# Token shift moved into the fetching transfers, and one projection moved ahead of two W2 products

## The chip, the cores and the metric

The kernel runs on one NeuronCore of a Trainium2 chip. The metric is device time in microseconds (us) of one execution, as the median of several runs. The engines are TensorE (PE; its weight loads are listed as PEld), VectorE (DVE), ScalarE (ACT), GpSimd (POOL) and SyncE (SP), which here only starts transfers.

## What is computed

The input x is 16 sequences of 512 tokens with 128 features. A retention block with decay comes first, and then two layers (DEPTH = 2) of this form, cut to what matters:

```
def _layer(x, wqkv, qs, ksc, wo, lg, lb, w1, b1, w2, b2):
    h = shift_token(x)             # features 64..127 come from the token before; token 0 gets zeros
    q, k, v = split(h @ wqkv, 3)   # 8 heads of 64
    q = l2norm(q) * qs; k = l2norm(k) * ksc
    q, k = rotary_xpos(q, k)
    o = local_attention(q, k, v)   # windows of 64 tokens: a query sees its own window and the one before
    x = x + o @ wo
    h = layernorm(shift_token(x)) * lg + lb
    a, g = split(h @ w1 + b1, 2)
    return x + (a * gelu(g)) @ w2 + b2
```

A layer norm and a residual sum end the kernel.

## The kernel before

Tokens lie on the 128 partitions. A sequence is 4 tiles of 128 tokens (slots 0 to 3), so a layer's attention has 64 tiles, which run through a software pipeline. In one step of the loop each engine works on several tiles: PE projects q and k of the tile before (`b`), multiplies P with V for the tile four back (`o`), transposes q and k of the tile two back (`d`), projects v of `b`, transposes the first half of P for the tile three back (`h`), writes masks and scores of `d`, transposes P's second half and multiplies by wo. Nothing schedules this: each engine runs its own hand-written program in order, and semaphores carry every dependence.

Tiles come in pairs. In a step of an even slot ("pair step" below) PE also transposes x of two tiles from `xpair` (L1684), ahead of masks and scores. That needs `v_in`, since the transposes write bank 2, where the v projection stood until ACT evicted it to `va` (L778). ACT then evicts the transposed x to `hT` (L787, L788), and DVE makes the low-order part (L1294). The token shift is made here: `hT` has 513 columns, the upper 64 partitions are written one column further right than the lower 64, and so both ACT and DVE need two instructions of 64 partitions each.

Masks are matmuls of an identity with a mask tile into banks 3 (even heads) and 4 (odd heads). In slot 0 of a sequence's scores (which fall in the pair step of slot 2) they use all 128 rows of the array (L1617); in the others each uses 64 rows (L1619), one the lower and one the upper half. Scores (L1627) follow.

SP fetches `xpair` with one transfer of 128 x 1 KB (L421), two tiles ahead, behind the transfers that copy `va` to its neighbour windows in `vb` (L427, L429).

After the attention of a layer its feed-forward part (FFN) runs by sequences: three W1 products of a sequence (L1730), GELU on ACT (L904) into `gl`, the gating on DVE into `u` (L1365), the W2 product (L1750) and the addition to x (L1373). W1 products use the PSUM banks `W1_BANKS = ((3, 4), (5, 6), (0, 2))`. At the end of layer 0's FFN the first steps of layer 1's attention are woven in: `beside(k)` runs step k behind the FFN step of sequence index 16 + k. Step 1 holds the first projection of layer 1, which writes banks 0, 1 and 2.

Of the kernel before, what the change touches and what calls it, by code (L numbers as in the profile page):

```python
# [202 lines left out]
def build(nc, x, wr, br, wqkv, qks, wo, lgb, w1, b1, w2, ident, shift, decay, ret_cols, ident2, rot, mask, out):  # L203
    with ExitStack() as ctx:
# [3 lines left out]
        def sem(name):  # L208
# [42 lines left out]
        hT = sb("hT", [P, 2, SEQ + 1])  # L251
# [50 lines left out]

        ps = ctx.enter_context(nc.psum_tensor("ps", [P, 8, 512], F32))
# [33 lines left out]
            "f_const", "f_diff", "f_sum", "f_sq", "f_read", "f_sq2", "f_v", "f_veps", "f_lnd", "f_seed", "f_y", "mom_read"))  # L337
        late_sum, late_scaled = sem("late_sum"), sem("late_scaled")
# [15 lines left out]
        FOLD = NT - 3  # L354

# [44 lines left out]
        def _(sp):  # L400
# [14 lines left out]
            for l in range(DEPTH):  # L415
                sp.wait_ge(stream, SEQS * l + 1)

                def fetch(t):

                    if t.opens_pair():  # L420
                        nc.sync.dma_start(xpair[:, t.slot // 2], xf[:, bass.ds(t.n, 2), :]).then_inc(xpair_in[t.slot // 2], 16)  # L421

                def step(t):
                    if t.there():

                        sp.wait_ge(v_in, t.done())
# [9 lines left out]
                fetch(Tile(l, 0, 0))  # L436
                tile_steps(sp, l, 0, NT, step)
# [16 lines left out]
        def _(pool):  # L454
            for i, (part, value) in enumerate((
                (hT[:, :, 0:1], 0.0),
                (vb[0:WIN, 0], 0.0),
                (u[96:P, CH - 1, :], 1.0),
                (eps_s[:, :], EPS),
                (stats[:, :, :, :], 0.0),  # L460
                (r_st[:, :, :, 1:5], 0.0),
                (r_st[:, :, :, 0:1], -0.5),
                (r_nb[:, :, 0:TILES, 1:2], 1.0),
                (r_nb[:, :, TILES:3 * TILES, 1:2], 0.0),
                (var[:, :, :], 1.0),
                (eps_t[:, :], EPS),
                (minus_half[:, :], -0.5),
                (minus_half8[:, :], -0.5),
                (minus_one[:, :], -1.0),
                (ss[:, :, 1:2], 1e-24),  # L470
                (root[:, :, 4:5], -0.5),
                (step_s[:, :, 1:2], 1.5),
            )):
                nc.gpsimd.memset(part, value).then_inc(setup_done, 1)
                pool.wait_ge(setup_done, i + 1)
# [203 lines left out]
        def _(act):  # L679
# [100 lines left out]
            def exponents(t):  # L780
# [111 lines left out]
            for l in range(DEPTH):  # L892
                tile_steps(act, l, BEGUN[l], NT + 1, step)

                def ffn(s, n):
                    g = l * SEQS + s

                    def gelu(c):
# [5 lines left out]
                        nc.scalar.activation(gl[c][0:rows, :], ps[0:rows, W1_BANKS[c][1], :], ACT.Gelu,  # L904
# [72 lines left out]
        def _(dve):  # L977
# [256 lines left out]
            def step(t, front=True, rest=True):  # L1234
# [55 lines left out]
                if t.opens_pair():  # L1290
                    dve.wait_ge(hT_hi, t.pair())
                    c = t.slot * P
                    for rows, k in ((slice(0, 64), 0), (slice(64, P), 1)):
                        last = nc.vector.tensor_tensor(hT[rows, 1, c + k:c + k + 2 * P].bitcast(F32R), ps[rows, t.x_bank(), 0:2 * P],  # L1294
                                                       hT[rows, 0, c + k:c + k + 2 * P], ALU.subtract)
                    last.then_inc(hT_lo, 1)
# [46 lines left out]
            for l in range(DEPTH):  # L1343
                tile_steps(dve, l, BEGUN[l], NT + 1, step)

                def ffn(s, n):
# [7 lines left out]
                    if on(n, 2):  # L1354
                        r = g - 2
                        for c in range(CH):
# [5 lines left out]
                            if past(n, 3):  # L1362
# [3 lines left out]
                                out=u[0:rows, c, :], in0=ps[0:rows, W1_BANKS[c][0], :], scalar=b1_s[0:rows, 0, c:c + 1],  # L1366
                                in1=gl[c][0:rows, :], op0=ALU.add, op1=ALU.mult).then_inc(u_ready, 1)
                    if l + 1 == DEPTH and on(n, 4) and (n is None or n <= SEQS):
# [15 lines left out]
                    if n == FFN_HEAD - 2 and l + 1 < DEPTH:  # L1384
                        rotation(l + 1)
# [64 lines left out]
                seq_steps(dve, 3, 4, ffn, lambda k: step(Tile(l + 1, 0, k)) if l + 1 < DEPTH else None)  # L1450
# [3 lines left out]
        def _(pe):  # L1454
# [114 lines left out]
            def step(t, front=True, rest=True, behind_values=None, between=None):  # L1569
# [5 lines left out]
                if t.at(1):  # L1575
# [28 lines left out]

                def scores():

                    if t.at(2) and not t.layer:
                        pe.wait_ge(decayed, SEQS)
                        pe.wait_ge(state_in, SEQS)
                    if d.there():  # L1610
                        pe.wait_ge(qkT_in, d.done(2))
                        rows = [slice(par * DH, (par + 1) * DH) for par in range(2)]
                        for par, r in enumerate(rows):
                            if d.back(1).there():
                                pe.wait_ge(p_ready, 2 * d.back(1).done() - 1 + par)
                            if d.slot == 0:
                                mm(ps[:, 3 + par, :], id_b[:, :], mask_b[:, 0:512], start=True, stop=False, skip_group_check=True)  # L1617
                            else:
                                mm(ps[:, 3 + par, :], id2_b[r, :], mask_b[r, 512:1024], start=True, stop=False,  # L1619
                                   skip_group_check=True)  # L1620
# [35 lines left out]
                if t.at(2) and t.layer:  # L1656
                    pe.wait_ge(stream, SEQS * (t.layer + 1))
                if t.at(2) and not t.layer:
# [17 lines left out]
                transpose_p(0)  # L1676
                if t.opens_pair():
# [4 lines left out]
                    pe.wait_ge(xpair_in[t.slot // 2], 16 * (t.layer * SEQS + t.batch + 1))  # L1682
                    for i in range(2):
                        last = nc.tensor.transpose(ps[:, t.x_bank(), i * P:(i + 1) * P], xpair[:, t.slot // 2, i, :], id_f[:, :])  # L1684
                    last.then_inc(xT_done, 1)
                scores()
# [27 lines left out]
            for l in range(DEPTH):  # L1714
                tile_steps(pe, l, BEGUN[l], NT + 1, step)

                def parts(s, n):
                    g = l * SEQS + s

                    def w1_product(c):  # L1720
# [4 lines left out]
                        if past(n, 3):  # L1725
                            pe.wait_ge(u_ready, CH * (r - 1) + c + 1)
                        for h in range(2):
                            cols = slice(h * HID + c * HC, h * HID + c * HC + rows)
                            for w_part, x_part in ((0, 0), (0, 1), (1, 0)):
                                last = mm(ps[0:rows, W1_BANKS[c][h], :], w1_hl[:, w_part, cols].bitcast(F32R),  # L1730
# [13 lines left out]
                    def w2_product(chunks):  # L1744

                        r = g - 3
                        for c in chunks:
                            pe.wait_ge(u_ready, CH * r + c + 1)
                            for i in range(TILES):
                                last = mm(ps[:, w2_bank(n), i * P:(i + 1) * P], u[0:HC, c, i * P:(i + 1) * P], w2_s[:, c, :],  # L1750
# [5 lines left out]
                def ffn(s, n):  # L1756
# [12 lines left out]
                    if on(n, 2):  # L1769
                        w1_product(1)  # L1770
                        w1_product(2)
                    if on(n, 3):
# [34 lines left out]
                seq_steps(pe, 3, 3, ffn, lambda k: step(Tile(l + 1, 0, k)) if l + 1 < DEPTH else None)  # L1807
# [36 lines left out]
```

## Time and profile before

| | us |
|---|---|
| median of 3 runs | 1438.96 (1434.90 to 1440.02) |
| profiled execution, its own time | 1444.06 |
| span of the profiled execution | 1442.3 |

| engine | busy us | share of the span |
|---|---|---|
| PE | 1360.0 | 94% |
| ACT | 1212.4 | 84% |
| DVE | 1097.6 | 76% |
| POOL | 1042.0 | 72% |

Retention fills the time up to about 115 us, layer 0's attention that up to 635, its FFN that up to 770, layer 1's attention that up to 1290, and its FFN the rest. A start time in a row is in us from the start of the span; the number behind it is how long that group was busy. Behind a row, in brackets, stands how long the engine had been idle and what ended that. Matmuls overlap, so a group's end is modelled; the distance between starts is firmer. In slot 2 the profile recorded one of the two L1617 matmuls.

### The profile page before, as it was taken

The numbers are of one execution on the slowest core, as the hardware profiler recorded it, in microseconds if no ns is written. First come the engines' busy times: TensorE is split into PE (matmuls) and PEld (weight loads), VectorE is DVE, ScalarE is ACT, GpSimd is POOL, SyncE is SP. The second block draws the span as 40 slices with busy tenths as digits, with TensorE's granted clock in tenths as the row PEclk, the third lists the DMA queues.
The fourth block names the chain that finished last, engine by engine and source line by source line (L and its number), as shares of the span: only waits on it lengthen the run. The fifth ranks groups of instructions, "written<-read, shape, count | busy, mean of one in ns | idle before, by whom it ended". The sixth has DMA issues, their size and how long they took to land.

```text
span 1442.3 us, 44300 instructions
## 1 busy us (share of the span) xinstructions
PE 1360.0 (94%) x14991; PEld 1103.3 (76%) x15023; DVE 1097.6 (76%) x3161; ACT 1212.4 (84%) x3927; POOL 1042.0 (72%) x980
## 2 busy tenths in 40 slices
PE   7988899999999999989998999999999999998997
PEld 6976677777777777777886777777777777777786
DVE  6867788888888888874545888888888888884566
ACT  5766899999999999975565999999999999985676
POOL 5878888878887888772322888788878887783566
PEclk9998999999999999999999999999999999999999
DMA  5101111111111111101000211111111111100012
GB/s 159 44 12 38 34 33 44 33 40 33 44 33 36 33 44 33 41 13 36 1 0 19 57 37 36 33 43 33 40 33 42 34 36 33 43 21 1 23 36 59
DMA packets 48094, 52.01 MB, mean 36 GB/s; under 512 B 6204, under 2 KB 32800, under 8 KB 48032
## 3 DMA queue, kind: packets, MB, share of 16 engines
q1 hardware_dynamic: 45296, 48.65, 13.5%
q10 hardware_dynamic: 2736, 2.58, 0.6%
q8 instruction: 34, 0.56, 0.2%
q14 instruction: 28, 0.23, 0.1%
HBM read 9.26 MB, written 4.19 MB: 9 GB/s over the span
## 4 chain that ended last, share of the span: by engine, by line
PE 60%; ACT 24%; issue 7%; DVE 5%; POOL 2%; DMA 1%; ACTq 0%; SPq 0%; DVEq 0%; POOLq 0%
ACT prob L714 14%; PE ps L1730 9%; PE ps L1590 9%; PE ps L1627 8%; PE ps L1602 7%; PE ps L1750 5%; PE ps L1651 5%; PE ps L1668 4%; PE ps L1703 4%; ACT sq L732 3%; ACT va L778 3%; ACT kT L772 3%; PE ps L1619 2%; PE ps L1684 2%; DMA x<-in_x_dram 1%
## 5 line engine op out<-in xcount | busy, mean ns | idle before, releaser
L714 ACT ACTIVATE prob<-ps,smax 128x128 f32<-128x128 f32 x1024 | 366.0, 391 | 6.5 <-DVE smax L1252 6.5
L1258 DVE TENSOR_TENSOR sT<-ps,tab 128x512 f32<-128x512 f32 x512 | 326.0, 678 | 44.4 <-ACT sq L732 42.0
L512 POOL TENSOR_TENSOR prob<-prob,rsum 128x512 f32<-128x512 f32 x256 | 266.3, 1041 | 104.7 <-DVE rsum L1244 104.6
L497 POOL TENSOR_TENSOR qk_sum<-sT 128x1024 f32<-128x1024 f32 x128 | 302.3, 2362 | 52.0 <-DVE sT L1258 51.0
L1590 PE MATMUL ps<-wqkv_hl,hT 128*128 128x512 f32 x1152 | 332.9, 415 | 1.6 <-DVE u L1365 1.1
L505 POOL TENSOR_TENSOR qk_sum<-qk_sum,rn 128x512 f32<-128x512 f32 x256 | 261.8, 1044 | 68.0 <-DVE rn L1312 62.9
L714 ACT ACTIVATION_READ_ACCUMULATOR prob<-ps,smax 128x1 f32 x1024 | 237.0, 231 | 0.0
L1590 PEld LDWEIGHTS ps<-wqkv_hl,hT 128*128 128x128 f32 x1152 | 199.6, 191 | 30.8 <-issue 2.2
L1252 DVE TENSOR_REDUCE smax<-ps 128x4 f32<-128x512 f32 x256 | 175.1, 684 | 48.6 <-PE ps L1627 46.4
L723 ACT ACTIVATE pT<-ps 128x512 f32<-128x512 f32 x256 | 160.9, 629 | 42.0 <-PE ps L1602 41.6
L1602 PE MATMUL ps<-id_f,prob 128*128 128x128 f32 x1024 | 166.5, 286 | 9.0 <-POOL prob L512 6.3
L1730 PE MATMUL ps<-hnT_hl,w_hl 128*114 128x512 f32 (+1 forms) x576 | 156.1, 418 | 4.4 <-DVE u L1365 4.2
L1602 PEld LDWEIGHTS ps<-id_f,prob 128*128 128x128 f32 x1024 | 109.0, 142 | 63.1 <-issue 29.1
L1668 PE MATMUL ps<-id_f,qk_sum 128*128 128x128 f32 x1024 | 143.6, 282 | 12.3 <-POOL qk_sum L505 12.0
L1276 DVE TENSOR_REDUCE ss<-sq 128x16 f32<-128x1024 f32 x128 | 154.7, 1209 | 0.0
L1651 PEld LDWEIGHTS ps<-pT,vb 128*64 128x64 f32 x2048 | 118.0, 136 | 45.3 <-issue 44.2
L732 ACT ACTIVATE sq<-ps 128x512 f32<-128x512 f32 x256 | 142.2, 620 | 10.3 <-PE ps L1590 8.2
L1627 PE MATMUL ps<-kT,qT 64*64 64x128 f32 (+1 forms) x4096 | 142.6, 270 | 0.0
L1627 PEld LDWEIGHTS ps<-kT,qT 64*64 64x64 f32 x4096 | 111.4, 134 | 35.9 <-issue 35.9
L1651 PE MATMUL ps<-pT,vb 128*64 128x64 f32 x2048 | 138.6, 231 | 0.0
L1703 PE MATMUL ps<-wo_s,oT 128*128 128x128 f32 x1024 | 137.7, 277 | 0.0
L1651 PE MATMUL ps<-pT,va 128*64 128x64 f32 x2048 | 132.4, 222 | 0.0
(205 smaller groups left out, 2486.5 us busy)
## 6 DMA issues: line engine op xcount, KB each, us to landing
vb<-va SPq DMA_DIRECT2D x224, 128.0 KB, 2.2
xpair<-xf SPq DMA_DIRECT2D x64, 128.0 KB, 2.0
x<-in_x_dram SPq DMA_DIRECT2D x16, 256.0 KB, 2.8
out_dram<-x SPq DMA_DIRECT2D x15, 256.0 KB, 2.3
wqkv_s<-in_wqkv_dram SPq DMA_DIRECT2D x1, 768.0 KB, 4.7
wqkv_s<-in_wqkv_dram ACTq DMA_DIRECT2D x1, 768.0 KB, 4.5
w_s<-in_w_dram ACTq DMA_DIRECT2D x2, 341.0 KB
rot_s<-in_rot_dram SPq DMA_DIRECT2D x1, 512.0 KB, 6.0
```

The lines of the kernel that those rows point to most:

```text
L497: nc.gpsimd.tensor_tensor(qk_sum[:, :, :], qk_c[:, :, :], qk_s[:, :, :], ALU.add).then_inc(summed, 1)
L505: nc.gpsimd.tensor_tensor(part, part, rn[:, w * HEADS:(w + 1) * HEADS].unsqueeze(2).to_broadcast([P, HEADS, DH]), ALU.mult).then_inc(qk_re ...
L512: nc.gpsimd.tensor_tensor(part, part, rsum[:, a * PAIRS:(a + 1) * PAIRS].unsqueeze(2).to_broadcast([P, PAIRS, P]), ALU.mult).then_inc(pn_r ...
L714: last = nc.scalar.activation(prob[:, j, :], ps[:, 3 + a, i * P:(i + 1) * P], ACT.Exp, bias=smax[:, j:j + 1], accum_out=psum_p[:, j:j + 1])
L1258: return nc.vector.tensor_tensor(dst[:, w, :].rearrange("p a (h d) -> p a h d", d=DH)[:, :, :, to:to + n], ps[:, w, :].rearrange("p a (h d ...
L1590: last = mm(ps[:, w, :], hT[:, x_part, c:c + P].bitcast(F32R), wqkv_hl[:, w_part, w * INNER:(w + 1) * INNER].bitcast(F32R), start=(x_part ...
L1602: last = nc.tensor.transpose(ps[:, 5 + a, i * P:(i + 1) * P], prob[:, a * PAIRS + i, :], id_f[:, :])
L1627: last = mm(ps[half * WIN:(half + 1) * WIN, 3 + par, (i + 1) * P - (hi - lo):(i + 1) * P], qT[r, i * P + half * WIN:i * P + (half + 1) * W ...
L1651: last = mm(ps[par * DH:(par + 1) * DH, 7, i // 2 * P + q.start:i // 2 * P + q.stop], values[:, o.slot, i, :], pT[:, j, q], start=True, st ...
L1668: last = nc.tensor.transpose(ps[:, 5 + w, i * P:(i + 1) * P], qk_sum[:, w, i * P:(i + 1) * P], id_f[:, :])
L1703: last = mm(ps[:, 2, 2 * P:3 * P], oT[:, i * P:(i + 1) * P], wo_s[:, i, :], start=(i == 0), stop=(i == PAIRS - 1))
L1730: last = mm(ps[0:rows, W1_BANKS[c][h], :], w1_hl[:, w_part, cols].bitcast(F32R), hnT_hl[:, x_part, :].bitcast(F32R), start=(w_part + x_par ...
```

## The change

Five edits. (1) The token shift is made by SP: a pair is fetched by three transfers (lower 64 features of all rows; upper 64 features of 127 rows, one row further down; and that of row 0 from the last row of the tile before), three tiles ahead, so `hT` has 512 columns and ACT and DVE evict it with one instruction each of 128 partitions. (2) The even heads' mask stands ahead of the x transposes. (3) In layer 0's FFN, step 1 of layer 1's attention stands, on PE and DVE, behind the last W1 products and ahead of two W2 products. (4) For that, the W1 products of the last sequence use the banks in rotated order (chunk 0 in banks 0 and 2), in both layers, and chunk 0 waits for the last gating of the sequence before. (5) The last sequence's gated values of layer 0 go to buffers of their own (`u_late`), so that their gating needn't wait for the W2 product before.

```diff
-        hT = sb("hT", [P, 2, SEQ + 1])
+        hT = sb("hT", [P, 2, SEQ])
...
+        u_late = rz0, rz1, rv1
...
+        def w1_bank(c, n, h):
+            return W1_BANKS[(c - 1 if n == SEQS + 1 else c) % CH][h]
...
                     if t.opens_pair():
-                        nc.sync.dma_start(xpair[:, t.slot // 2], xf[:, bass.ds(t.n, 2), :]).then_inc(xpair_in[t.slot // 2], 16)
+                        k, here = t.slot // 2, bass.ds(t.n, 2)
+                        nc.sync.dma_start(xpair[:, k, :, 0:DH], xf[:, here, 0:DH]).then_inc(xpair_in[k], 16)
+                        nc.sync.dma_start(xpair[1:P, k, :, DH:P], xf[0:P - 1, here, DH:P]).then_inc(xpair_in[k], 16)
+                        if k:
+                            nc.sync.dma_start(xpair[0:1, k, :, DH:P], xf[P - 1:P, bass.ds(t.n - 1, 2), DH:P]).then_inc(xpair_in[k], 16)
+                        else:
+                            nc.sync.dma_start(xpair[0:1, k, 1:2, DH:P], xf[P - 1:P, bass.ds(t.n, 1), DH:P]).then_inc(xpair_in[k], 16)
...
-                        if t.at(2):
+                        if t.at(1):
                             sp.wait_ge(stream, SEQS * l + 2)
-                        fetch(t.back(-2))
+                        fetch(t.back(-3))
...
-                    nc.scalar.activation(hT[0:64, 0, c:c + 2 * P].bitcast(F32R), ps[0:64, t.x_bank(), 0:2 * P], ACT.Copy)
-                    nc.scalar.activation(hT[64:P, 0, c + 1:c + 2 * P + 1].bitcast(F32R), ps[64:P, t.x_bank(), 0:2 * P],
-                                         ACT.Copy).then_inc(hT_hi, 1)
+                    nc.scalar.activation(hT[:, 0, c:c + 2 * P].bitcast(F32R), ps[:, t.x_bank(), 0:2 * P], ACT.Copy).then_inc(hT_hi, 1)
...
-                            if past(n, 3):
+                            late = n == SEQS + 1 and l + 1 < DEPTH
+                            if late:
+                                dve.wait_ge(late_ones, 1)
+                            elif past(n, 3):
                                 dve.wait_ge(w2_done, CH * (r - 1) + c + 1)
...
+                    if n == SEQS + 1 and l + 1 < DEPTH:
+                        step(Tile(l + 1, 0, 1))
...
                     if t.layer:
-                        pe.wait_ge(gelu_done, CH * SEQS * t.layer)
-                        pe.wait_ge(u_ready, CH * SEQS * t.layer)
+                        pe.wait_ge(gelu_done, CH * SEQS * t.layer - 2)
+                        pe.wait_ge(u_ready, CH * SEQS * t.layer - 2)
...
+                mask(0)
                 if t.opens_pair():
                     if t.back(1).there():
                         pe.wait_ge(v_in, t.back(1).done())
...
+                if d.there():
+                    pe.wait_ge(qkT_in, d.done(2))
+                mask(1)
                 scores()
...
-                        if past(n, 3):
+                        if n == SEQS + 1:
+                            pe.wait_ge(u_ready, CH * r if c == 0 else CH * (r - 1) + c)
+                        elif past(n, 3):
                             pe.wait_ge(u_ready, CH * (r - 1) + c + 1)
```

In the loop of the attention, the pair step of slot 2, PE's program stands thus before; `prob` is P, `xpair` the fetched x, `mask_b` the masks, and the first scores follow:

```order
L1602 MATMUL ps<-id_f,prob 128x128 [waits pn_ready,qkT_in]
L1602 MATMUL ps<-id_f,prob 128x128 x3
L1679 REGISTER_ALU
L1682 ISA [waits v_in]
L1684 MATMUL ps<-id_f,xpair 128x128 [waits xpair_in1]
L1684 MATMUL ps<-id_f,xpair 128x128
L1617 MATMUL ps<-mask_b,id_b 128x512 [waits p_ready,qkT_in]
L1617 MATMUL ps<-mask_b,id_b 128x512 [waits p_ready]
L1627 MATMUL ps<-kT,qT 64x64 x2
```

And now, at the same place:

```order
L1621 MATMUL ps<-id_f,prob 128x128 [waits pn_ready,qkT_in]
L1621 MATMUL ps<-id_f,prob 128x128 x3
L1633 MATMUL ps<-mask_b,id_b 128x512 [waits p_ready]
L1705 REGISTER_ALU
L1708 ISA [waits v_in]
L1710 MATMUL ps<-id_f,xpair 128x128 [waits xpair_in1]
L1710 MATMUL ps<-id_f,xpair 128x128
L1633 MATMUL ps<-mask_b,id_b 128x512 [waits p_ready,qkT_in]
L1646 MATMUL ps<-kT,qT 64x64 x2
```

One of two masks has moved ahead of the wait for `v_in`.

At the end of layer 0's FFN, PE before: the last W1 products of the last sequence, the W2 product of the sequence before it, and then the first projection of layer 1 (`wqkv_hl`, `hT`):

```order
L1730 MATMUL ps<-hnT_hl,w_hl 113x512 [waits u_ready]
L1730 MATMUL ps<-hnT_hl,w_hl 113x512 x5
L1750 MATMUL ps<-w_s,u 128x128 [waits u_ready,stream]
L1750 MATMUL ps<-w_s,u 128x128 x3
L1750 MATMUL ps<-w_s,u 128x128 [waits u_ready]
L1750 MATMUL ps<-w_s,u 128x128 x3
L1750 MATMUL ps<-w_s,u 128x128 [waits u_ready]
L1750 MATMUL ps<-w_s,u 128x128 x3
L1590 MATMUL ps<-wqkv_hl,hT 128x512 [waits u_ready,gelu_done,hT_lo,wqkv_lo]
L1590 MATMUL ps<-wqkv_hl,hT 128x512 x8
```

And now, where `rz` is the first buffer of `u_late`:

```order
L1765 MATMUL ps<-hnT_hl,w_hl 113x512 [waits u_ready]
L1765 MATMUL ps<-hnT_hl,w_hl 113x512 x5
L1609 MATMUL ps<-wqkv_hl,hT 128x512 [waits u_ready,gelu_done,hT_lo,wqkv_lo]
L1609 MATMUL ps<-wqkv_hl,hT 128x512 x8
L1785 MATMUL ps<-w_s,u 128x128 [waits u_ready,stream]
L1785 MATMUL ps<-w_s,u 128x128 x3
L1785 MATMUL ps<-w_s,u 128x128 [waits u_ready]
L1785 MATMUL ps<-w_s,u 128x128 x3
L1785 MATMUL ps<-w_s,u 128x128 [waits u_ready]
L1785 MATMUL ps<-w_s,u 128x128 x3
L1785 MATMUL ps<-w_s,rz 128x128 [waits u_ready]
```

The projection has moved ahead of that W2 product, and so also ahead of the one of the last sequence.

SP's queue in the loop, slots 1 and 2, before:

```order
L427 DMA vb<-va 64x512 [waits v_in]
L429 DMA vb<-va 64x512
L426 REGISTER_ALU
L427 DMA vb<-va 64x512 [waits v_in]
L429 DMA vb<-va 64x512
L421 ISA
L421 DMA xpair<-xf 128x256
```

And now:

```order
L443 DMA vb<-va 64x512 [waits v_in]
L445 DMA vb<-va 64x512
L432 ISA
L432 DMA xpair<-xf 128x2x64
L433 ISA
L433 DMA xpair<-xf 127x2x64
L437 ISA
L437 DMA xpair<-xf 1x16x4
```

The fetch has moved from slot 2 to slot 1, and is three transfers.

## Rows read from the trace of the kernel before

**Rows 1.** Who waited for whom: us in total, times, longest us.

```profile
PE ps L1684 <- ACT va L778: 24.2, 61, 0.7
```

**Rows 2.** Chain that ended last, 400 to 433 us: start us, us, what.

```profile
410.75 0.02 ACT pT L723
...
416.10 0.49 ACT va L778
...
416.71 0.44 PE ps L1684 x2
...
426.79 0.02 ACT pT L723
```

**Rows 3.** Timeline of PE, a pair step of slot 0: start us, us, instruction.

```profile
400.70 0.43 PE L1684 MATMUL ps<-id_f,xpair 128*128 128x128 f32 x2 [0.39 <-ACT va L778]
401.07 0.39 PE L1619 MATMUL ps<-mask_b,id_b 64*128 64x512 bf16 x2
401.39 1.10 PE L1627 MATMUL ps<-kT,qT 64*64 64x128 f32 x32
...
402.92 1.13 PE L1703 MATMUL ps<-wo_s,oT 128*128 128x128 f32 x8
```

**Rows 4.** Timeline of PE, the next pair step, slot 2.

```profile
416.71 0.44 PE L1684 MATMUL ps<-id_f,xpair 128*128 128x128 f32 x2 [0.39 <-ACT va L778]
417.20 0.38 PE L1617 MATMUL ps<-mask_b,id_b 128*128 128x512 bf16 x1
417.51 1.10 PE L1627 MATMUL ps<-kT,qT 64*64 64x64 f32 x32
...
419.04 1.06 PE L1703 MATMUL ps<-wo_s,oT 128*128 128x128 f32 x8
```

**Rows 5.** Timeline of ACT, the pair step of rows 3.

```profile
401.17 0.38 ACT L787 ACTIVATE hT<-ps 64x256 fp32r<-64x256 f32 x1
...
403.12 0.60 ACT L723 ACTIVATE pT<-ps 128x512 f32<-128x512 f32 x1 [0.16 <-PE ps L1602]
```

**Rows 6.** Timeline of DVE, the pair step of rows 3.

```profile
401.98 0.86 DVE L1294 TENSOR_TENSOR hT<-ps,hT 64x256 fp32r<-64x256 f32 x2 [0.95 <-ACT hT L788]
```

**Rows 7.** DMA of the whole span: queue 1 with packets, MB, share of 16 engines; issues of one line.

```profile
q1 hardware_dynamic: 45296, 48.65, 13.5%
...
xpair<-xf SPq DMA_DIRECT2D x64, 128.0 KB, 2.0
```

**Rows 8.** DMA from 20 to 45 us, while 512-byte rows of x are loaded.

```profile
q1 hardware_dynamic: 4596, 2.29, 30.9%
```

**Rows 9.** Timeline of PE, from layer 0's FFN to layer 1's attention.

```profile
763.53 4.38 PE L1730 MATMUL ps<-hnT_hl,w_hl 128*114 128x512 f32 x18
767.75 2.84 PE L1750 MATMUL ps<-w_s,u 114*128 114x128 f32 x24
771.71 2.33 PE L1590 MATMUL ps<-wqkv_hl,hT 128*128 128x512 f32 x9 [1.11 <-DVE u L1365]
...
780.75 0.63 PE L1668 MATMUL ps<-id_f,qk_sum 128*128 128x128 f32 x4 [1.96 <-POOL qk_sum L505]
...
786.22 1.99 PE L1627 MATMUL ps<-kT,qT 64*64 64x64 f32 x32
```

**Rows 10.** Timeline of DVE, the same stretch.

```profile
763.66 0.75 DVE L1365 SCALAR_TENSOR_TENSOR u<-ps,b_s,qT 113x512 f32<-113x512 f32 x1
```

**Rows 11.** Timeline of ACT, the same stretch.

```profile
768.65 1.28 ACT L963 ACT_TABLE_LOAD   x1
772.67 1.30 ACT L732 ACTIVATE sq<-ps 128x512 f32<-128x512 f32 x2 [2.74 <-PE ps L1590]
```

**Rows 12.** Chain that ended last, 1395 to 1443 us, the end of layer 1's FFN.

```profile
1427.56 0.69 ACT qT L904
```

**Rows 13.** Timeline of PE, the end of layer 1's FFN.

```profile
1423.14 4.38 PE L1730 MATMUL ps<-hnT_hl,w_hl 128*114 128x512 f32 x18
```

**Rows 14.** Timeline of DVE, the same stretch.

```profile
1423.49 0.75 DVE L1365 SCALAR_TENSOR_TENSOR u<-ps,b_s,qT 113x512 f32<-113x512 f32 x1
```

More of the change, by code:

```diff
@@ L436, in _ @@
                 fetch(Tile(l, 0, 0))
+                fetch(Tile(l, 0, 2))
                 tile_steps(sp, l, 0, NT, step)
@@ L455, in _ @@
             for i, (part, value) in enumerate((
-                (hT[:, :, 0:1], 0.0),
+                (xpair[0:1, 0, 0, DH:P], 0.0),
                 (vb[0:WIN, 0], 0.0),
@@ L1292, in step @@
                     c = t.slot * P
[L1293 to L1296, printed above, removed]
+                    nc.vector.tensor_tensor(hT[:, 1, c:c + 2 * P].bitcast(F32R), ps[:, t.x_bank(), 0:2 * P],
+                                            hT[:, 0, c:c + 2 * P], ALU.subtract).then_inc(hT_lo, 1)
                 maxima(0)
@@ L1384, in ffn @@
                     if n == FFN_HEAD - 2 and l + 1 < DEPTH:
+                        nc.vector.memset(u_late[CH - 1][96:P, :], 1.0).then_inc(late_ones, 1)
                         rotation(l + 1)
@@ L1449, in _ @@
                 statistics(late[3].back(5))
-                seq_steps(dve, 3, 4, ffn, lambda k: step(Tile(l + 1, 0, k)) if l + 1 < DEPTH else None)
+                seq_steps(dve, 3, 4, ffn, lambda k: step(Tile(l + 1, 0, k)) if l + 1 < DEPTH and k != 1 else None)
         @block.tensor
@@ L1603, in transpose_p, with mask @@
                         last.then_inc(pT_done, 1)
+                rows = [slice(par * DH, (par + 1) * DH) for par in range(2)]
+                def mask(par):
+                    if d.there():
+                        r = rows[par]
+                        if d.back(1).there():
+                            pe.wait_ge(p_ready, 2 * d.back(1).done() - 1 + par)
+                        if d.slot == 0:
+                            mm(ps[:, 3 + par, :], id_b[:, :], mask_b[:, 0:512], start=True, stop=False, skip_group_check=True)
+                        else:
+                            mm(ps[:, 3 + par, :], id2_b[r, :], mask_b[r, 512:1024], start=True, stop=False, skip_group_check=True)
                 def scores():
-                    if t.at(2) and not t.layer:
-                        pe.wait_ge(decayed, SEQS)
-                        pe.wait_ge(state_in, SEQS)
                     if d.there():
[L1611 to L1620, printed above, removed]
                         for i in range(PAIRS):
@@ L1657, in step @@
                     pe.wait_ge(stream, SEQS * (t.layer + 1))
+                if t.at(2) and t.layer:
+                    pe.wait_ge(gelu_done, CH * SEQS * t.layer)
+                    pe.wait_ge(u_ready, CH * SEQS * t.layer)
                 if t.at(2) and not t.layer:
@@ L1676, in step @@
                 transpose_p(0)
+                if t.at(2) and not t.layer:
+                    pe.wait_ge(decayed, SEQS)
+                    pe.wait_ge(state_in, SEQS)
+                mask(0)
                 if t.opens_pair():
@@ L1681, in step @@
                         pe.wait_ge(hnT_in, SEQS * t.layer)
-                    pe.wait_ge(xpair_in[t.slot // 2], 16 * (t.layer * SEQS + t.batch + 1))
+                    pe.wait_ge(xpair_in[t.slot // 2], 48 * (t.layer * SEQS + t.batch + 1))
                     for i in range(2):
@@ L1715, in _, with u_of @@
                 tile_steps(pe, l, BEGUN[l], NT + 1, step)
+                def u_of(c, n):
+                    return u_late[c] if n == SEQS + 2 and l + 1 < DEPTH else u[:, c, :]
                 def parts(s, n):
@@ L1771, in ffn @@
                         w1_product(2)
+                    if n == SEQS + 1 and l + 1 < DEPTH:
+                        step(Tile(l + 1, 0, 1))
                     if on(n, 3):
@@ L1806, in _ @@
                 parts(3, 3)[2](range(CH - 1))
-                seq_steps(pe, 3, 3, ffn, lambda k: step(Tile(l + 1, 0, k)) if l + 1 < DEPTH else None)
+                seq_steps(pe, 3, 3, ffn, lambda k: step(Tile(l + 1, 0, k)) if l + 1 < DEPTH and k != 1 else None)
 def kernel(L0_attn_x, L0_attn_Wq, L0_attn_bq, L0_attn_Wk, L0_attn_bk, L0_attn_Wv, L0_ffn_wqkv, L0_ffn_q_scale,
```

10 lines of the change are left out of this document (6 added, 4 removed).

## The prediction

> **What bounds the kernel now.** By the shares of busy time PE is the engine that has least to spare, with 94%, and ACT follows with 84%. Such shares don't tell what an edit is worth, so I read the waits next, then the chain that ended last, then the timelines of PE, ACT and DVE in one pair of steps. The reader should look for the one wait that returns each time. It is PE's wait ahead of the transposes of x, for ACT's eviction of v: 61 times, 24.2 us in all, 0.39 each in the rows that I use [rows 1, 3, 4]. The chain shows how it belongs to a loop through two engines [rows 2]: ACT evicts P of the odd step (410.75), works on until the end of va (416.10 + 0.49 = 416.59), 0.12 later PE starts the x transposes (416.71), and PE then works until it releases the next pT of that kind (426.79). One round is 426.79 − 410.75 = 16.04 us for two tiles; 5.84 of it is ACT's, 10.08 PE's. In the attention only work of PE behind the transposes, or of ACT ahead of va, is on that path. The evictions to hT, which the token shift doubles, lie behind the transposes on ACT, and a little later in the same step ACT waits 0.16 for PE at pT [rows 5]. So ACT has slack just where edit 1 makes it faster.
>
> **The change part by part.** I sum against the profiled execution's 1444.06 us, which is 5.1 above the median; the difference is then applied to the median. About 30 pairs of each kind run in the steady part of the two layers.
>
> Edit 2, pair steps of slot 2. Both masks use all 128 rows here and run one after the other; from the transposes to the scores it is 417.51 − 416.71 = 0.80 [rows 4]. One mask moves into the wait of 0.39. W1 products of as many columns start every (767.75 − 763.53) / 18 = 0.234 [rows 9]; so the path should lose about 0.23, and the wait keep 0.16. The bounds: 0.11 if what is left costs as much as in slot 0, where the distance is 401.39 − 400.70 = 0.69 [rows 3], and 0.31, the distance from mask to scores [rows 4]. I take 0.23, the row of the same number of columns. 30 x 0.23 = 6.9.
>
> Edit 2, pair steps of slot 0. Here the two masks use half of the rows each and stand only 401.39 − 401.07 = 0.32 ahead of the scores [rows 3], no longer than one alone, so they run side by side. Splitting them takes away nothing: the second still costs its 0.32. What may be gained comes from edit 1: the wo products of this step need hT's low part ahead of them, and take 1.13 instead of 1.06 [rows 3, 4]; ACT and DVE now bring hT 0.38 + 0.43 earlier (below). I take 0.07. The bounds: a gain of 0.17 if the overlap of mask and transposes shortens their 0.37 as well, and a loss of 0.23 if mask and transposes of different row use cost their full 0.32 + 0.37 ahead of the scores, 0.30 more than the wait of 0.39 holds, less the 0.07. 30 x 0.07 = 2.1. The loop then gives −9.0, with ends at −14.4 and +3.6.
>
> Edit 1, the engines. ACT loses one eviction of 0.38 a pair [rows 5], DVE half of 0.86, thus 0.43 [rows 6]. On the path that is 0: ACT's next step waits for PE anyway, and DVE waited 0.95 for hT. If that cover weren't there, the gain would be rival A's.
>
> Edit 1, SP. A fetch had 2.0 us from issue to landing [rows 7], and PE isn't seen to wait for it, so it had at least that lead; one step more (8.02, half a round) makes at least 10.0. Three transfers cost SP two more issues; behind them stand only the copies to vb, whose readers come tiles later. The memset of one row instead of one column on POOL is ahead of everything. I take 0; the trace shows no transfer of 127 partitions, and what such a one could cost is rival C.
>
> Edits 3 to 5, from layer 0's FFN to layer 1's attention. W1 chunk 0 of the last sequence used to start at 763.53 [rows 9]; it now waits for the gating that ends at 763.66 + 0.75 = 764.41 [rows 10], 0.88 later. Its 18 matmuls have a pitch of 4.22 in all, so the projection can start at 768.63 instead of 771.71, where it waited 1.11 behind a W2 product for the last gating [rows 9]. It isn't worth those 3.1 us: ACT's square came 0.96 behind the projection's start, at 772.67 [rows 11], so PE now allows it at 769.6; but ACT's last GELU and the table load behind it (768.65 + 1.28 = 769.93) come 0.88 later too, at 770.81. The squares gain 1.8. From there the normalization and rotation run on DVE and POOL to PE's next transposes at 780.75, for which PE waited 1.96 [rows 9]. That wait covers the W2 product that now follows the projection: PE has lost 3.1 ahead of the projection and gained one product of (771.71 − 1.11 − 767.75) = 2.85, so it is done before 778.9. I take −1.8, between 0 and −3.1; past that, the 32 scores at 786.22 need 1.99 where the loop needs 1.10 [rows 3, 9], and a denser stretch might spare some of that. Layer 1's first pair is fetched a step earlier, which I put at −0.3 by the wait and mask of one pair step. The memset for `u_late` is in DVE's idle time: 0.
>
> Edit 4, the end of layer 1's FFN. The rotation of banks holds there too, with no projection to gain. W1 chunk 0 started at 1423.14 [rows 13]; it now waits for the gating that ends at 1423.49 + 0.75 = 1424.24 [rows 14]. The chain that ended last goes through these products into the GELU at 1427.56 [rows 12], so the end comes 1.1 later. Bounds 0.9 and 1.15.
>
> Sum: −9.0 − 1.8 − 0.3 + 1.1 = −10.0. 1444.06 − 10.0 = 1434.1, and the median 1438.96 − 10.0 = **1429.0 us**.
>
> **The rivals.** A: the shed work of ACT counts, and PE's wait goes altogether. Then the loop gives the 24.2 of rows 1: −24.2 − 1.0 = −25.2, 1413.8. For it speaks that this wait is ACT's; against it the 0.16 that ACT waits for PE right behind the hT evictions [rows 5].
>
> B: in slot 0 the split costs PE time, as a 64-row mask now stands between P's transposes and those of x, which use 128 rows, and the other mask has no partner. With 0.15 lost, two thirds of the bound, a pair of pairs gains 0.23 − 0.15 = 0.08, 30 of them 2.4: −3.4, 1435.6. For it: the masks of slot 0 do run side by side now. Against it: the scores already go from 128 to 64 rows in each step, with no gap to be seen at 401.39 [rows 3]. The Trainium skill, "TensorEngine Tiling (Array Packing)", section "Key Properties", has it as a rule that a change of tiling mode drains TensorE; no row here shows such a drain by itself.
>
> C, the slower side: the second transfer of a fetch, 127 rows x 2 tiles, is 254 pieces of 256 bytes. Suppose that all of them go through one of the 16 DMA engines, since 127 rows can't be shared out evenly; no row here shows such a transfer. While 512-byte rows of x were loaded, a packet took 0.309 x 16 x 25 / 4596 = 26.9 ns of an engine [rows 8]; then 254 take 6.8 us, with 2.0 of latency 8.8, which is under the 10.0 of lead. Over the whole span a packet took 0.135 x 16 x 1442.3 / 45296 = 68.8 ns [rows 7], of 1 KB on average; then it is 17.5 us, longer than the round of 16.04, and every round waits for it: 60 x 1.46 = 88 us, −1.0 for the rest, 1525.9. It decides for good from 16.04 / 254 = 63 ns. Pieces of 256 bytes are nearer to the 512-byte rows, so I hold it unlikely. The Trainium skill, "DMA: Bandwidth & Descriptors", section "Why a DMA increments its semaphore by 16 and not by 1", has the rule by which a count that 16 doesn't divide is spread over fewer engines, which for 127 leaves one.
>
> D: the move at the end of layer 0 doesn't do what it says, as the chain from W1 to the rotation sets the time and the projection only waits elsewhere. Then the 0.88 by which W1 starts later stays: −9.0 + 0.9 − 0.3 + 1.1 = −7.3, 1431.7. For it: the table load on ACT already eats over a third of the gain.
>
> **How the numbers follow.** My forecast gets 0.64, with 1425 to 1433 as its own range (the bounds of slot 2's pairs and of the transition); A 0.07, B 0.13, C 0.06, D 0.10. About 0.5%, 7.2 us here, is what a measurement of this kernel can tell from no change; the line is at 1431.8. The forecast is above it in some 0.10 of its 0.64; with A and half of D, faster has 0.66. B, the rest of D and that part of the forecast make 0.28 for no difference; C is 0.06. The range reaches to B's upper side and to the forecast's best bounds, 1423 to 1437; A and C and a little of B stay out.
>
> **What would show it.** The round should fall from 16.04 to about 15.9, unevenly: by 0.23 where the pair step is of slot 2, by 0.07 in slot 0. PE's wait ahead of the x transposes should be near 0.16 per pair, and ACT's wait for PE at pT about 0.4 longer. The fetch should land within 10 us. Layer 1's first squares should come 1.8 earlier in distance from the last W1 products' old start, and the last GELU chain 1.1 later. I am wrong if PE waits for xpair, if slot 0's pair step grows, or if the wait at the transposes vanishes with ACT having no slack left.

## The result, and the profile after

| | us |
|---|---|
| before, median of 6 runs | 1438.31 |
| changed kernel, median of 6 runs | 1430.49 (1428.95 to 1431.22) |
| ratio | 0.9944, 95% interval 0.9931 to 0.9957 |

By the medians that is 7.8 us, by the ratio 0.56% (6.2 to 9.9 us by the interval), where the prediction had 10.0. The profiled executions stand further apart, 1427.1 against 1442.3 us of span; that of before took 1444.06, longer than each of the six runs (at most 1440.02), so the two traces are compared below stretch by stretch, and not by their ends.

**The loop of the attention.** Who waited for whom in the changed kernel, the rows that answer to [rows 1] and one of ACT (us in total, times, longest us):

```profile
ACT pT L740 <- PE ps L1621: 65.9, 126, 1.3
...
PE ps L1710 <- ACT va L795: 5.7, 29, 0.5
```

The 61 waits of PE, 24.2 us, have become 29 waits, 5.7 us: only the pair steps of slot 2 still have one of such a size, as the timeline of PE shows for a pair step of slot 0 and then one of slot 2 [rows 3, 4]:

```profile
397.02 0.63 PE L1621 MATMUL ps<-id_f,prob 128*128 128x128 f32 x4
397.58 0.39 PE L1635 MATMUL ps<-mask_b,id_b 64*128 64x512 bf16 x1
398.04 0.43 PE L1710 MATMUL ps<-id_f,xpair 128*128 128x128 f32 x2
398.41 0.39 PE L1635 MATMUL ps<-mask_b,id_b 64*128 64x512 bf16 x1
398.72 1.10 PE L1646 MATMUL ps<-kT,qT 64*64 64x128 f32 x32
399.76 0.66 PE L1621 MATMUL ps<-id_f,prob 128*128 128x128 f32 x4
400.25 1.06 PE L1732 MATMUL ps<-wo_s,oT 128*128 128x128 f32 x8
...
413.49 0.38 PE L1633 MATMUL ps<-mask_b,id_b 128*128 128x512 bf16 x1
414.05 0.44 PE L1710 MATMUL ps<-id_f,xpair 128*128 128x128 f32 x2 [0.18 <-ACT va L795]
414.32 0.38 PE L1633 MATMUL ps<-mask_b,id_b 128*128 128x512 bf16 x1
414.63 1.10 PE L1646 MATMUL ps<-kT,qT 64*64 64x64 f32 x32
```

In slot 2 the distance from the x transposes to the scores was 0.80 and is 414.63 − 414.05 = 0.58: 0.22 less. In slot 0 it was 0.69 and is 0.68. There the mask that moved ahead has filled the old wait, but its partner now stands alone behind the transposes and still needs 398.72 − 398.41 = 0.31. The round that starts in slot 0 lasts 414.05 − 398.04 = 16.01, as before.

ACT evicts hT once, and waits longer at the next pT [rows 5], 0.68 for 0.16 (timeline of ACT):

```profile
398.51 0.38 ACT L804 ACTIVATE hT<-ps 128x256 fp32r<-128x256 f32 x1
...
400.45 0.60 ACT L740 ACTIVATE pT<-ps 128x512 f32<-128x512 f32 x1 [0.68 <-PE ps L1621]
```

**From layer 0's FFN to layer 1's attention.** The timeline of PE [rows 9]:

```profile
754.50 2.84 PE L1785 MATMUL ps<-w_s,u 114*128 114x128 f32 x24
...
758.35 4.40 PE L1765 MATMUL ps<-hnT_hl,w_hl 128*114 128x512 f32 x18 [0.79 <-DVE u L1381]
762.58 2.25 PE L1609 MATMUL ps<-wqkv_hl,hT 128*128 128x512 f32 x9
...
772.75 0.63 PE L1690 MATMUL ps<-id_f,qk_sum 128*128 128x128 f32 x4 [1.18 <-POOL qk_sum L522]
...
776.28 1.10 PE L1646 MATMUL ps<-kT,qT 64*64 64x64 f32 x32
777.31 1.66 PE L1609 MATMUL ps<-wqkv_hl,hT 128*128 128x512 f32 x6
```

And two rows of before that weren't shown, the W2 product ahead of all this and the projection behind the scores:

```profile
760.72 2.84 PE L1750 MATMUL ps<-w_s,u 114*128 114x128 f32 x24
...
788.13 1.69 PE L1590 MATMUL ps<-wqkv_hl,hT 128*128 128x512 f32 x6
```

Counted from that W2 product, the last W1 products start 758.35 − 754.50 = 3.85 behind it, 1.04 later than before (2.81); the projection 8.08, 2.91 earlier (10.99); the transposes of q and k 18.25, 1.78 earlier (20.03); but the projection behind the first scores 22.81 instead of 27.41, 4.60 earlier. Between the last two the scores of before had needed 1.99; now they need 1.10. ACT shows why the squares gain less than the projection [rows 11]:

```profile
763.49 1.28 ACT L978 ACT_TABLE_LOAD   x1
764.78 1.09 ACT L749 ACTIVATE sq<-ps 128x512 f32<-128x512 f32 x2
```

They start right behind the table load, 10.28 after the W2 product instead of 11.95: 1.67 earlier.

**The end of layer 1's FFN.** Timeline of PE, then of ACT [rows 12, 13]:

```profile
1404.12 2.84 PE L1785 MATMUL ps<-w_s,u 114*128 114x128 f32 x24
1407.97 4.42 PE L1765 MATMUL ps<-hnT_hl,w_hl 128*114 128x512 f32 x18 [1.00 <-DVE u L1381]
```

```profile
1412.42 0.69 ACT L919 ACTIVATE qT<-ps,b_s 113x512 f32<-113x512 f32 x1 [0.72 <-PE ps L1765]
```

The W1 products now wait 1.00 for the gating, and the last GELU comes 1412.42 − 1404.12 = 8.30 after the W2 product, 1.28 later than before (1427.56 − 1420.54 = 7.02, the W2 product of before starting at 1420.54).

### The profile page after: what moved, and what is told of

The parts are those of the page before. It is cut to its first block, busy times and chain, and to the rows that moved or that the text cites. A ratio compares the mean times of both kernels' runs of the same rounds, so it can differ in the third digit from the quotient of the medians.

```text
span 1427.1 us, 44460 instructions
## 1 busy us (share of the span) xinstructions
PE 1362.1 (95%) x15023; PEld 1097.3 (77%) x15023; DVE 1067.2 (75%) x3098; ACT 1182.2 (83%) x3863; POOL 1043.9 (73%) x980
## 4 chain that ended last, share of the span: by engine, by line
PE 72%; ACT 14%; issue 5%; DVE 5%; POOL 3%; ACTq 0%; DMA 0%; DVEq 0%; POOLq 0%
PE ps L1609 13%; PE ps L1646 9%; PE ps L1765 8%; PE ps L1621 8%; ACT prob L731 8%; PE ps L1670 7%; PE ps L1690 6%; PE ps L1732 6%; PE ps L1785 4%; PE ps L1635 3%; PE ps L1710 2%; ACT sq L749 1%; ACT kT L789 1%; ACT va L795 1%; DVE u L1381 1%
## 5 line engine op out<-in xcount | busy, mean ns | idle before, releaser
L731 ACT ACTIVATION_READ_ACCUMULATOR prob<-ps,smax 128x1 f32 x1024 | 240.4, 235 | 0.0
```

The source lines that it names most:

```text
L731: last = nc.scalar.activation(prob[:, j, :], ps[:, 3 + a, i * P:(i + 1) * P], ACT.Exp, bias=smax[:, j:j + 1], accum_out=psum_p[:, j:j + 1])
```

## The experiments

The first four ran beside each other (before had a median of 1440.6 there), the next four in a second group (before 1438.5), the last two in a third (before 1439.1). Ratios are to before in the same group. "Rounds" are mean distances of x transposes over the steady part of a layer, that which starts in slot 2 first. 0.1% is 1.4 us here. From one profile to another of the same kernel the rounds differ by some 0.02: the changed kernel had 15.83 and 16.01 in its first one, and 15.80 and 15.99 in the one of the table.

| run | median us | ratio, 95% interval | rounds us |
|---|---|---|---|
| edit 1 alone | 1441.8 | 1.0011 (0.9995 to 1.0028) | 16.02, 15.99 |
| edits 1 and 2 | 1432.5 | 0.9950 (0.9935 to 0.9966) | 15.80, 15.99 |
| without edit 2 | 1438.0 | 0.9982 (0.9965 to 0.9999) | 16.02, 15.99 |
| fetch two tiles ahead | 1442.4 | 1.0010 (0.9992 to 1.0029) | 15.93, 16.03 |
| changed kernel again | 1430.4 | 0.9945 (0.9931 to 0.9958) | 15.80, 15.99 |
| rotation in layer 0 only | 1425.9 | 0.9909 (0.9894 to 0.9924) | 15.80, 15.99 |
| both masks ahead | 1411.9 | 0.9816 (0.9802 to 0.9829) | 15.59, 15.67 |
| both masks, rotation in layer 0 only | 1411.7 | 0.9817 (0.9803 to 0.9830) | 15.59, 15.67 |
| edits 1 and 2, with filler | 1430.0 | 0.9941 (0.9927 to 0.9955) | 15.85, 16.04 |
| two tiles ahead, transfer cut | 1431.5 | 0.9948 (0.9934 to 0.9961) | 15.79, 15.99 |

**Edit 1 alone.** The changed kernel, with the masks, the order of the FFN's end and its banks as before (its edit is shown in part).

```diff
-                mask(0)
                 if t.opens_pair():
...
                 if d.there():
                     pe.wait_ge(qkT_in, d.done(2))
+                mask(0)
                 mask(1)
                 scores()
...
-            return W1_BANKS[(c - 1 if n == SEQS + 1 else c) % CH][h]
+            return W1_BANKS[c][h]
...
-                    if n == SEQS + 1 and l + 1 < DEPTH:
-                        step(Tile(l + 1, 0, 1))
```

> Edit 1 alone: the fetch with the shift in it, three tiles ahead, and the single evictions to hT; masks and both FFNs as before. Theory (in the attention only PE work behind the x transposes, or ACT work between the odd step's pT and va, is on the path): ACT and DVE shed their 0.38 and 0.43 a pair into waits; the wo products of slot 0 close up from 1.13 to 1.06, but nothing comes of that; both rounds stay at 16.01 to 16.04, the wait ahead of the x transposes at 0.39, and the median within 1.5 us of before's 1438.3. Rival (what ACT sheds counts): the wait of 0.39 shrinks and the rounds fall by 0.1 to 0.38, 1415 to 1432. Rival (what slot 0's wo products gain counts): slot 0's round falls by 0.07, 1436.

Waits of this run:

```profile
ACT pT L740 <- PE ps L1618: 73.0, 126, 1.3
...
PE ps L1706 <- ACT va L795: 24.2, 61, 0.9
```

PE's wait is still the 24.2 us of before; what ACT shed has gone into its own wait at pT, 73.0 us where before had 41.6. The interval includes no change at all. The rival by which ACT's shed time counts falls, and so does slot 0's 0.07: its wo products did close up (1.06), and that round is 15.99 for 16.01 in before, no more apart than two profiles of one kernel.

**Edits 1 and 2.** As the run before, with `mask(0)` ahead of the transposes as in the change.

> Edits 1 and 2; both FFNs and the way into layer 1 as before. Theory: the round that begins with slot 2 falls from 16.04 to 15.83, the other stays at 16.01; 30 x 0.21 = 6.3 off before's 1438.3, so 1432.0; against the changed kernel the end is 1.0 earlier and layer 1's start 1.8 later, some 0.8 apart. Rival (the move at the end of layer 0 is worth the 4.6 us that the two profiles show there, a half-clock stretch and all): 3.6 slower than the changed kernel, 1434.1.

The slot-2 round is 0.22 shorter than in the run beside it, the other unchanged. Over 26 rounds of a layer that is 2.86 us (413.28 for 416.14), in both layers. The median lies close to both figures expected, and doesn't tell them apart.

**Without edit 2.** The changed kernel with only the mask put back (the first two hunks of the first diff).

> The changed kernel with the even heads' mask back behind the x transposes. Theory: the mask of slot 2's pair steps is the whole gain of the loop; the round goes back from 15.83 to 16.04, the wait to 0.39 in both slots, 30 x 0.21 = 6.4 on top of 1430.5: 1436.9. Rival (the fetch and what ACT sheds carry the gain): under 2 us slower than the changed kernel, under 1432.5.

The rounds are those of edit 1 alone, and the time lies 0.0037 of before, 5.3 us, above the changed kernel's ratio: the mask is the gain of the loop. Against edit 1 alone this run is 3.8 us faster by the medians, with intervals of some 2.4 us on each; that is what the edits at the FFNs' ends bring together.

**Fetch two tiles ahead.**

```diff
-                        if t.at(1):
+                        if t.at(2):
                             sp.wait_ge(stream, SEQS * l + 2)
-                        fetch(t.back(-3))
+                        fetch(t.back(-2))
...
                 fetch(Tile(l, 0, 0))
-                fetch(Tile(l, 0, 2))
```

> The changed kernel with the fetch issued a step later, in slots 2 and 0 as before: two tiles ahead, with some 6.5 us from issue to use in place of 14.5. If the 127-row transfer takes the 8.8 us that the lower of my two bounds gives (26.9 ns a piece on one engine and 2.0 of latency), PE waits about 2.3 us for it in each pair step: some 60 x 2.3 = 138 us, about 1570. If it lands within 6.5 us, nothing changes: 1429 to 1432. Anything between gives the landing time.

It came between the two. Waits of this run:

```profile
PEld ps L1709 <- DMA xpair<-xf: 30.1, 55, 1.8
...
PE ps L1709 <- DMA xpair<-xf: 13.6, 49, 3.2
```

and SP's timeline, with the transposes that use the pair, on PE:

```profile
411.14 0.76 SPq L433 DMA_DIRECT2D xpair<-xf  x1
412.04 2.70 SPq L435 DMA_DIRECT2D xpair<-xf  x1
```

```profile
416.80 0.44 PE L1709 MATMUL ps<-id_f,xpair 128*128 128x128 f32 x2 [0.19 <-DMA xpair<-xf]
```

PE waits for the fetch in nearly every round. The transposes start 416.80 − 411.14 = 5.66 after the issue of the 127-row transfer, and 2.06 after the end of the third issue, that of a single row, which takes SP 2.70. The DMA of this run from 412.4 to 416.2 shows why (packets, MB, share of 16 engines):

```profile
q1 hardware_dynamic: 252, 0.06, 7.5%
```

In these 3.8 us next to nothing moves but the pieces of 256 bytes, one every 15 ns, at 17 GB/s; the share is little over 6.3%, that of one engine out of 16. So they go one behind the other, as rival C supposed.

The rounds add 2.2 us a layer (415.5 for 413.3). The longest wait, 3.19, stands once, at layer 1's start (798.78), and the granted clock falls to its lower level right there:

```profile
801.00:804.00 3.00, 3.00 (x30) 2.67 (x23) 1.79 (x5) 1.03 (x4) 0.65 (x1) 0.50 0.00 0
```

(From window and length on: busy us and instructions of PE, PEld, DVE, ACT, POOL; granted clock, DMA share, GB/s.) Layer 1's first three distances of x transposes make 56.05 us here and 50.03 in the changed kernel run again. The lead that edit 1 adds is needed, though the transfer took 5.7 us and not the 8.8 that I had allowed.

**The changed kernel again, and the rotation in layer 0 only.**

```diff
-        def w1_bank(c, n, h):
-            return W1_BANKS[(c - 1 if n == SEQS + 1 else c) % CH][h]
+        def w1_bank(c, n, h, l):
+            return W1_BANKS[(c - 1 if n == SEQS + 1 and l + 1 < DEPTH else c) % CH][h]
...
-                        if n == SEQS + 1:
+                        if n == SEQS + 1 and l + 1 < DEPTH:
                             pe.wait_ge(u_ready, CH * r if c == 0 else CH * (r - 1) + c)
```

> The changed kernel once more, as the base for the three runs beside it: 1429 to 1433, rounds of 15.83 (slot 2) and 16.01 (slot 0).

> The changed kernel with edit 4 (rotated W1 banks, chunk 0 behind the last gating) in layer 0 only. Theory: layer 1 has no projection to gain by it, and its last W1 products start 1.0 earlier, so does the end: 1.0 off the changed kernel. Rival (the end of the last layer hangs on another chain, of POOL and the final norm): no difference.

The timeline of PE at the end:

```profile
1406.23 2.84 PE L1785 MATMUL ps<-w_s,u 114*128 114x128 f32 x24
1408.83 4.45 PE L1765 MATMUL ps<-hnT_hl,w_hl 128*114 128x512 f32 x18
```

The W1 products start 2.60 after the W2 product instead of 3.85, and from the last GELU of the sequence before to the last of all it is 6.28 instead of 7.48: 1.2 us. The medians differ by 4.5 us here, but by 0.2 in the pair of runs below, with intervals of some 2 us on each. The 1.2 is what the traces show; what more the first pair of medians holds stays open.

**Both masks ahead, without and with the rotation in layer 1.**

```diff
                 mask(0)
+                if d.there():
+                    pe.wait_ge(qkT_in, d.done(2))
+                mask(1)
                 if t.opens_pair():
...
-                if d.there():
-                    pe.wait_ge(qkT_in, d.done(2))
-                mask(1)
                 scores()
```

> The changed kernel with the odd heads' mask ahead of the x transposes too (and with it the wait for the evicted qT and kT). Theory (only PE work behind the transposes is on the path): in slot 0 the two masks run side by side again, 0.32 in a wait of 0.39, and the transposes stand right ahead of the scores: 0.68 from the transposes to the scores becomes about 0.37, so that round falls by 0.31. In slot 2 they take 0.46, more than the 0.39 by 0.07: 0.58 becomes 0.37, less those 0.05 or so: 0.16. 30 x 0.47 = 14 off the changed kernel, about 1416.5. Rival (ACT is the engine that now sets the round, since PE already waits only 0.07 in slot 0): the wait moves to another place of the round, and under 5 us are gained.

> The edits of the two runs before together, as the version that might be fastest: by the theory 15 off the changed kernel, 1415.5; by the rivals 0 to 6 off.

The timeline of PE, a pair step of slot 2 and the next one of slot 0, of the first of the two:

```profile
408.06 0.38 PE L1633 MATMUL ps<-mask_b,id_b 128*128 128x512 bf16 x1
408.40 0.43 PE L1713 MATMUL ps<-id_f,xpair 128*128 128x128 f32 x2
408.76 1.10 PE L1646 MATMUL ps<-kT,qT 64*64 64x64 f32 x32
...
423.53 0.39 PE L1635 MATMUL ps<-mask_b,id_b 64*128 64x512 bf16 x2
423.99 0.44 PE L1713 MATMUL ps<-id_f,xpair 128*128 128x128 f32 x2
424.35 1.10 PE L1646 MATMUL ps<-kT,qT 64*64 64x128 f32 x32
```

The scores stand 0.36 behind the transposes in both slots. Slot 0's round falls by 0.32, as the two masks run side by side again, now inside the wait; slot 2's by 0.21. The gain over the changed kernel is 18.5 us by the medians; 2 x 6.9 = 13.8 of it are in the 52 rounds of the two stretches of loop, the rest isn't accounted for. It is somewhat more than the 14 expected; ACT as the new bound falls. This is the fastest version, 27 us ahead of before.

**Filler ahead of layer 1's first transposes of q and k.** Added to the kernel of edits 1 and 2; the 7 products are additional work whose output nobody reads.

```diff
+                if t.at(2) and t.layer:
+                    for i in range(7):
+                        mm(ps[:, 7, :], id_b[:, :], mask_b[:, 0:512], start=True, stop=True, skip_group_check=True)
                 if d.there():
                     for w in range(2):
                         pe.wait_ge(qk_ready, 2 * d.done() - 1 + w)
```

> Edits 1 and 2 with both FFNs as before (the second run's kernel), and 7 additional mask products into a bank that nobody reads then, put on PE where it waits 1.96 us for POOL ahead of layer 1's first transposes of q and k. They take 7 x 0.23 = 1.6 us, inside that wait. With the old order the clock granted to PE fell to half right behind that wait in each of three profiles (0.50 to 0.61 in a stretch of 3 us), with the new order in none, where PE waits 1.2 there. Theory (it is PE's idle time there that brings the half-clock stretch, and the moved products spare it by filling it): no stretch at half clock behind the wait, and the distance from the last GELU of layer 0 to the ninth va of layer 1, 71.66 in the second run, falls by 1 to 3 us, to about 69 to 70. Rival (the stretch comes from something else in the order): it stays at 71.6 or grows.

The engines by stretches of 3 us (window, length; busy us and instructions of PE, PEld, DVE, ACT, POOL; granted clock, DMA share, GB/s), of before, of edits 1 and 2, and of those with filler, each from the transposes of q and k on:

```profile
781.00:784.00 3.00, 2.72 (x11) 1.72 (x9) 2.22 (x4) 1.20 (x2) 1.40 (x2) 0.57 0.00 0
784.00:787.00 3.00, 2.09 (x26) 1.35 (x30) 0.71 (x2) 1.83 (x5) 1.56 (x1) 0.50 0.37 81
```

```profile
777.00:780.00 3.00, 2.77 (x11) 1.52 (x9) 1.10 (x3) 1.27 (x3) 1.92 (x1) 0.61 0.00 0
```

```profile
773.00:776.00 3.00, 2.20 (x13) 1.35 (x13) 2.42 (x4) 1.80 (x3) 1.40 (x2) 1.00 0.00 0
```

With the wait filled, the clock stays at its upper level, 2.4 GHz; 0.50 is the lower, 1.2 GHz. PE's way from the first projection of layer 1 to the one behind the first scores takes 777.50 − 763.91 = 13.59 us with filler, 781.24 − 766.59 = 14.65 without: the stretch cost 1.06 there. In before, where it lasted longer, the way took 788.13 − 771.71 = 16.42, of which the mask makes 0.22; so it cost before 16.42 − 0.22 − 13.59 = 2.6 us. The distance named in the expectation fell from 71.66 to 70.83, that is 0.83 and less than the 1 to 3 expected; the loop's rounds are 0.05 longer in this run, on both slots, and why stays open.

This is one profile with filler. Its weight comes from the others: at this place the wait was 1.96 or 1.97 us and half clock followed in all three profiles with the old order, and in none of the nine where the wait was filled or 1.2 at most. But an idle time doesn't bring it each time. Early in layer 0's FFN, PE waits 1.81 us for DVE in the same way in both kernels; behind it the kernel before ran at half clock in its profile and the changed kernel didn't (the kernel before first):

```profile
662.00:665.00 3.00, 3.00 (x13) 2.61 (x12) 1.04 (x5) 2.21 (x4) 1.28 (x2) 0.50 0.13 44
```

```profile
658.00:661.00 3.00, 2.62 (x17) 2.05 (x17) 1.63 (x9) 2.22 (x4) 1.71 (x2) 1.00 0.10 22
```

From the W2 product ahead of that wait to the next one it is 669.29 − 657.92 = 11.37 us in before and 663.01 − 654.20 = 8.81 in the changed kernel, 2.56 that no edit made; of the twelve profiles five are like before's there. Such stretches are one reason why two single profiles can't be compared by their ends.

**Two tiles ahead, the transfer of 127 rows cut into 112 and 15.**

```diff
-                        nc.sync.dma_start(xpair[1:P, k, :, DH:P], xf[0:P - 1, here, DH:P]).then_inc(xpair_in[k], 16)
+                        for r in (slice(0, 112), slice(112, P - 1)):
+                            nc.sync.dma_start(xpair[r.start + 1:r.stop + 1, k, :, DH:P], xf[r, here, DH:P]).then_inc(xpair_in[k], 16)
```

> The fourth run's kernel (fetch two tiles ahead) with the transfer of 127 rows cut into two, of 112 and 15 rows. Theory (254 pieces go through one DMA engine, hold up the issue of the transfer behind them, 2.6 us on SP, and land some 5 us after their issue): 112 rows are shared by 16 engines, 15 by 15; SP's last issue gets short, the waits for xpair in the rounds (49 on PE, 13.6 us, in the fourth run) go, rounds of 15.80 and 15.99 again and 4 us or more less than the fourth run's 1442. Rival (the landing time comes from the small pieces or the number of transfers): the waits stay or grow.

SP's timeline:

```profile
407.66 1.76 SPq L434 DMA_DIRECT2D xpair<-xf  x2
409.57 0.72 SPq L436 DMA_DIRECT2D xpair<-xf  x1
```

The last issue takes 0.72 for 2.70, no wait for xpair is left among the waits of PE, and the time is that of the changed kernel. It was the transfer of 127 rows that came late, not the number of transfers nor the size of the pieces. The Trainium skill, "DMA: Bandwidth & Descriptors", section "Why a DMA increments its semaphore by 16 and not by 1", has the rule that a transfer goes through the largest number of engines, up to 16, that divides the outer dimension of both its sides, here the partitions: one engine for 127, 16 for 112. The two runs agree with it, by the 17 GB/s without a break in the one and the wait that went in the other.

## Why the prediction was right, and where it wasn't

**The bound.** The reading that PE's work behind the x transposes is on the path, and ACT's hT work isn't, held in each run that touched it: edit 1 alone, edit 2 taken back, and both masks ahead.

**Edit 2, slot 2.** 0.23 was taken; 0.22 was measured (0.80 to 0.58 in the trace, 16.02 to 15.80 in the rounds). 30 x 0.22 = 6.6 for the 6.9 of the sum; 28 of the 30 are rounds of the steady part, and for the first of each layer the same 0.22 is taken.

**Edit 2, slot 0: this step failed.** The prediction put 0.07 a pair, 2.1 us, on the wo products that no longer wait for hT's low part. They don't: 1.13 became 1.06. But the round stayed at 16.01, and at 15.99 in the runs that set edit 2 in and out. PE's step behind wo starts 403.80 − 400.70 = 3.10 after the x transposes in before and 401.06 − 398.04 = 3.02 now; P's next transposes start 7.42 after them in both. Ahead of those PE's weight loads wait for ACT's eviction of qT (97 times, 27.3 us in before, 26.0 now), and ACT works without a gap from pT to there, as these rows of the changed kernel show (a wait, ACT's qT, PE's transposes of P):

```profile
PEld ps L1621 <- ACT qT L787: 26.0, 97, 1.2
...
404.64 0.67 ACT L787 ACTIVATE qT<-ps 128x512 f32<-128x512 f32 x1
...
405.46 0.65 PE L1621 MATMUL ps<-id_f,prob 128*128 128x128 f32 x4
```

The gain was on a piece of PE's work behind the release of pT, where ACT is the one that is waited for. The round was read as PE's from the transposes on, for 10.08 us; it passes through ACT once more in the odd step. So 2.1 of the forecast 10.0 had no path to the end.

**From layer 0 to layer 1: the chain was right, a term beside it was missing.** Forecast, and measured in brackets: W1 0.88 later (1.04), the projection 3.1 earlier (2.91), the squares 1.8 earlier (1.67), the transposes of q and k 1.8 earlier (1.78). What follows gained 4.60: 1.78 of the chain, 0.22 of the mask, and 2.6 of a half-clock stretch that doesn't occur any more. The prediction named the scores' 1.99, but gave this no price. The filler run speaks for PE's idle time ahead of it as what brings the stretch about; the move puts a W2 product into that idle time, and 1.18 of the 1.96 is left.

**The end of layer 1.** 1.1 later was forecast; 1.28 by the last GELU, and 1.2 came back with the rotation in layer 0 only.

**The sum.** With the measured terms it is −6.6 − 1.78 − 2.6 + 1.28 = −9.7, with 0 for slot 0 and nothing seen for the first pair's 0.3; with the 1.06 that the half-clock stretch cost in edits 1 and 2, in place of before's 2.6, it is −8.2. Measured were −7.8 (−9.9 to −6.2). That the forecast's total came as near as it did is in part luck: 2.1 that wasn't there and a stretch of 1 to 2.6 that wasn't priced nearly cancel. Edit 1 alone came out at 1.0011 with an interval from a gain of 0.7 to a loss of 4.0 us; a small loss of it outside the rounds would close the rest, but wasn't found.

**The rivals.** A falls with edit 1 alone. B is half right as to place (slot 0 gains nothing from its mask) but not as to loss: in slot 0 the 64-row mask follows 0.37 behind the start of the 128-row transposes as before (398.41 − 398.04, 401.07 − 400.70), and the round is no longer. C's mechanism is there, at a lower price: with the lead of before it costs 9.7 us by the medians (1442.4 against 0.9945 x 1440.6 = 1432.7), and edit 1's third tile of lead hides it. D falls by the 1.78.

## What to carry to other kernels

A wait is worth what can be moved into it from behind it, so look at what the moved piece leaves: one of two products that run side by side moves nothing, both together moved 0.32. Follow a round through each engine that is waited for, not only through the two at the largest wait, before a gain is put on it. And where a step moves work into PE's idle time, look for a stretch of half clock behind that wait, and give it a price, and a chance too, since the same wait had it in one profile and not in another.

## What was not expected of the hardware

Behind a transfer of 127 rows of 2 x 256 bytes the issue of the next one took SP 2.70 us, and 0.72 behind the cut one. Its pieces follow each other every 15 ns (252 in 3.8 us), little more than half of the 26.9 ns of my lower bound. An idle time of 1.96 us on PE was followed by a stretch at half clock in before, in edit 1 alone and in edits 1 and 2, one of 3.19 in the run with the fetch two tiles ahead, and what the filler (0.46) or the move (1.18) left of the 1.96 by none; but behind 1.81 in layer 0's FFN half clock came in the kernel before and not in the changed one. And the run with 7 products at one place of the program has rounds 0.05 us longer everywhere in the loop; that stays open.
